# A graph layer's edge work on TensorE, split over halves of the array

## The chip, the cores and the metric

One core of a Trainium2 chip runs the whole program. Its engines work side by side: TensorE (PE in the rows, with the loading of weights listed apart as PEld), VectorE (DVE), ScalarE (ACT), GpSimd (POOL) and SyncE (SP), which only starts transfers. They wait for each other through semaphores. The metric is the time of one execution on the device in microseconds.

## The reference

A graph with 6250 nodes of 64 features and 206,250 edges, sorted by destination. Every edge takes a key and a value of its source, a query of its destination and a projection of its own 64 features, forms four scores (heads of 16), and adds its weighted value to its destination. The sum is added to x and normalised.

```
Qh = (x @ Wq.T + bq).reshape(n, H, D); Kh, Vh alike        # H = 4, D = 16
Ee = (edge_attr @ We.T + be).reshape(-1, H, D)
score = (Kh[src] * Qh[dst] * (1.0 / np.sqrt(D)) * Ee).sum(-1)
score = jnp.exp(jnp.clip(score, -5.0, 5.0))
msg = Vh[src] * score[..., None]
wV = jax.ops.segment_sum(msg, dst, num_segments=n)
out = _layernorm(x + wV.reshape(n, H * D))
```

## The kernel before

**Setup.** TensorE computes k, v and q of all nodes; k and v go to a table in device memory (`kv_table`), q to another (`q_table`), as three bfloat16 parts whose sum is the float32 value. The q products of the setup (L379) take 128 columns of weights and 64 moving columns each.

**The loop.** The edges are cut into tiles of 128, and eight tiles make a group (T = 8, four pairs); there are 202 groups, and a slot (0 to 3) is the group's number modulo four. Four groups are called a turn here; the loop's body is one turn. Since the edges are sorted, all destinations of a group lie in a window of 64 nodes (W).

For a group, **SP** loads the edges' features (64 features of an even tile in the first 64 partitions, of the odd tile in the last 64), the destinations, the q rows of the window (twice, once for each half of the partitions, with zeros in the other half's columns) and source numbers. **GpSimd** gathers k and v of the sources with one indirect transfer for each tile (L263). The last tiles of a group are not gathered so: two of eight in slots 0 and 2, one of eight in slots 1 and 3, six of 32 in a turn. **TensorE** fetches them with one-hot matrices.

**TensorE's order** for the step of group g (`step`, L678) is written out by hand: edge products of the next group (`multiply_edges`: a bias matmul of 512 columns, then four of 128 by 128, one for a pair of tiles, against a matrix with We twice on its diagonal), its q (`fetch_q`: four pairs by three parts), a gather for the first one-hot tile of the group after that (`gather_x`: 14 matmuls of 448 columns), the turning of the next group's gathered x (`turn_x`), the sums of group g's messages per destination (`sum_messages`: eight matmuls of 64 by 64), the projection of the turned x to k and v (`project`), and a second gather where a group has two such tiles. A float32 matmul is run as two parts, so four of them show as eight in the trace.

**VectorE** (`step`, L819) multiplies k by q (kq), adds the former group's sums to acc, multiplies by the edge products (kqe), sums the heads, clips, makes one-hots for a tile ahead, selects and sums a gathered x (x_sel, xg_sb), waits for ScalarE's exponential, makes the messages (msg), and selects and makes one-hots once more. kq of a group waits until ScalarE has copied the projection's result from PSUM into kv (`pe_kv_made`).

**ScalarE** makes the one-hots of the destinations, the exponential, and two copies for each group: the turned x (L754) and the projected k and v (L761).

Of the kernel before, what the change touches and what calls it, by code (L numbers as in the profile page):

```python
# [24 lines left out]
T = 8  # L25
# [20 lines left out]
PE_BEFORE = (0, 2, 3, 5)  # L46
PE_EACH = 6
PE_SKIPPED = PE_BEFORE[PE_FROM]
Q = PE_EACH * ITERS - PE_SKIPPED
QROWS = Q // 3  # L50
# [3 lines left out]
assert BLOCK * V >= N and QROWS * 3 == Q and QROWS <= P  # L54


def gnn_kernel(nc, xT, x_nodes, x_blocks, w_kvq, We_t, be_row, src_tab, src_rows, src_cols, dst_tab,
               dst_rows, dst_first, attr, out):
    ctx = ExitStack()
    with ctx:  # L60
# [12 lines left out]
        r_table = nc.dram_tensor("r_table", [1, Q * P], F32, kind="Internal").ap()  # L73
# [9 lines left out]
        xg_t_sb = sb("xg_t_sb", [P, 2, P], F32)  # L83
# [9 lines left out]
        be_sb = sb("be_sb", [P, T, F], BF16)  # L93
        we_sb = sb("we_sb", [P, 2 * F], F32)
        idx = sb("idx", [P, SLOTS, T], I32)
        kv = sb("kv", [P, SLOTS, T, 2 * F], F32)
        q_win = sb("q_win", [P, SLOTS, 2, 3, F], BF16)
# [8 lines left out]
        be_f = sb("be_f", [P, F], F32, first)  # L106
        be_rest = sb("be_rest", [P, F], F32, first)
        be_parts = sb("be_parts", [P, 3, F], BF16, first)
# [25 lines left out]
        turn_bank = ps("turn_bank", [P, 4, P], F32)  # L134
        sum_ps = ps("sum_ps", [P, 4, P], F32)
# [4 lines left out]
        kv_banks = [ee_ps[0], ee_ps[1], qe_ps[0], qe_ps[1]]  # L140
        q_banks = [turn_bank, sum_ps, xg_banks[0]]

        def bank(b, n):
            return b[:].rearrange("p a b -> p (a b)")[:, 0:n]
# [89 lines left out]
        pe_kv_made = sem("pe_kv_made")  # L234
        window_moved = sem("window_moved")
        pass_sems = range(attr_loaded[0].num, window_moved.num + 1)
        assert len(pass_sems) == 6 * SLOTS + 26
# [4 lines left out]
        def pe_tiles(g, slot):  # L242

            return 0 if isinstance(g, int) and not PE_FROM <= g < PE_END else 2 - slot % 2
# [8 lines left out]

        def gathered(slot, turn):
# [3 lines left out]
            return turn * (T - 2 + slot % 2) + pool_tiles(slot, slot)  # L258
# [10 lines left out]
        with nc.Block() as block:  # L269
            @block.sync  # L270
            def _(sp):
# [9 lines left out]
                sp.dma_start(be_f[:, :], be_row.to_broadcast([P, F])).then_inc(be_loaded, 16)  # L281
# [10 lines left out]
                sp.wait_ge(consts_zeroed, 3)  # L292
                sp.dma_start(we_sb[0:F, 0:F], We_t).then_inc(we_loaded, 16)
                sp.dma_start(we_sb[F:2 * F, F:2 * F], We_t).then_inc(we_loaded, 16)
# [11 lines left out]
                sp.wait_ge(we_loaded, 16 * 2)  # L306
# [3 lines left out]
            def _(pool):  # L310
# [4 lines left out]
                pool.memset(we_sb[:, :], 0.0).then_inc(consts_zeroed, 1)  # L315
                pool.memset(be_sb[:, :, :], 0.0).then_inc(consts_zeroed, 1)
                pool.memset(q_win[:, :, :, :, :], 0.0).then_inc(consts_zeroed, 1)
# [5 lines left out]
                pool.memset(xg_t_sb[:, :, :], 1.0).then_inc(consts_zeroed, 1)  # L323
# [17 lines left out]
                for part in range(3):  # L341
                    row = slice(32 * part, 32 * part + 1)
                    pool.tensor_copy(be_sb[row, :, :], be_parts[row, part:part + 1, :].to_broadcast([1, T, F]))\
                        .then_inc(be_step, 1)
                    pool.wait_ge(be_step, 5 + part)
# [190 lines left out]
        with nc.Fori(0, passes) as this_pass:  # L536
            with nc.Block() as block:
                @block.sync
                def _(sp):
                    def load(g, i, slot):  # L540
# [11 lines left out]
                        sp.dma_start(q_win[0:W, slot, 0, :, :], rows).then_inc(q_loaded[slot], 16)  # L552
                        sp.dma_start(q_win[W:2 * W, slot, 1, :, :], rows).then_inc(q_loaded[slot], 16)
# [7 lines left out]
                    def load_next(g, i, slot):  # L561
# [5 lines left out]
                        if not (isinstance(g, int) and g < PE_FROM + SLOTS):  # L567
                            sp.wait_ge(src_onehot_made, first_q(i - 1, slot) + (2 - slot % 2))
                        sp.sem_inc(loads_begun, 1)
                        sp.wait_ge(ee_made, g - SLOTS + 1)  # L570
                        sp.wait_ge(dst_squared, g - SLOTS + 1)
                        sp.wait_ge(qe_made, g - SLOTS + 1)
# [38 lines left out]
                def _(pe):  # L611
                    def multiply_edges(g, i, slot):
# [3 lines left out]
                        if not (isinstance(g, int) and g < 2):  # L616
                            pe.wait_ge(kqe_made, g - 1)
                        ee = bank(ee_ps[slot % 2], n * P)

                        pe.matmul(ee, ones[:, :], be_sb[:, 0:2 * n, :].rearrange("p t f -> p (t f)"),  # L620
                                  start=True, stop=False)
                        for k in range(n):
                            mm = pe.matmul(ee[:, k * P:(k + 1) * P], attr_sb[:, slot, k * P:(k + 1) * P],  # L623
                                           we_sb[:, :], start=False, stop=(k == n - 1))
                        mm.then_inc(ee_made, 1)

                    def fetch_q(g, i, slot):
# [4 lines left out]
                        if not (isinstance(g, int) and g < 2):  # L632
                            pe.wait_ge(kq_made, g - 1)
# [5 lines left out]
                        mm.then_inc(qe_made, 1)  # L639
# [38 lines left out]
                    def step(g, i, j):  # L678
# [12 lines left out]
                        if turned:  # L691
                            project(g + 1, j + 1)
# [346 lines left out]
```

## Time and profile before

| | us |
|---|---|
| runs shown, median (lowest to highest) | 1712.15 (1711.58 to 1713.38) |
| profiled execution, its own time | 1711.82 |
| its span in the trace | 1710.0 |
| TensorE busy | 1647.4 |
| VectorE busy | 1318.7 |
| GpSimd busy | 1264.3 |
| ScalarE busy | 949.8 |

Busy time counts what an engine does and not what it waits for between two instructions, so GpSimd's gaps between gathers are not in it. A matmul's duration in the trace is longer than its step to the next one, since matmuls overlap; what a stretch of TensorE costs is therefore read from start to start.

### The profile page before, as it was taken

Reading aid. Unit: us, or ns where it says so; the run is one execution under the profiler, and the core shown is the slowest. Engines: PE = TensorE matmul, PEld = TensorE weight load, DVE = VectorE, ACT = ScalarE, POOL = GpSimd, SP = SyncE. Lnnn points to the kernel's source line nnn. Section 1 sums busy time; section 2 is a strip of 40 time slices with the busy share of each in tenths; the row PEclk is TensorE's granted clock in tenths of the full one; section 3 lists DMA queues with packets and bytes.
Section 4 is the critical chain, followed back from the end, with each engine's and each line's share of the span. In section 5 each row is a group of like instructions: output and inputs, shape, how many; then the busy total and the mean of one; then the engine's idle time right before and its main releaser. Section 6 shows DMA issues by size and latency. Waiting matters only on the chain. (4 is left out here: it accounts for less than half of the span.)

```text
span 1710.0 us, 47292 instructions
## 1 busy us (share of the span) xinstructions
PE 1647.4 (96%) x13048; PEld 1477.5 (86%) x13048; DVE 1318.7 (77%) x2199; ACT 949.8 (56%) x2857; POOL 1264.3 (74%) x1347
## 2 busy tenths in 40 slices
PE   5499999999999999999999999999999999999995
PEld 5388888888898898888888888888888988888884
DVE  7377877877877877878778778778778778778786
ACT  3355555655655655655555556556556556555554
POOL 5577777777777777777777777777777777777774
PEclk8699999999999999999999999999999999999997
DMA  9455455454554454544554555554555545445541
GB/s 295 132 145 133 133 143 133 133 143 133 135 138 137 136 134 136 139 133 132 144 133 132 144 134 133 143 134 134 138 137 136 133 138 139 133 131 145 134 121 60
DMA packets 198911, 236.04 MB, mean 138 GB/s; under 512 B 96759, under 2 KB 123197, under 8 KB 198701
## 3 DMA queue, kind: packets, MB, share of 16 engines
q1 hardware_dynamic: 156812, 149.57, 30.1%
q0 software_dynamic: 42080, 86.26, 20.9%
q8 instruction: 8, 0.13, 0.0%
q14 instruction: 11, 0.08, 0.0%
HBM read 228.28 MB, written 7.38 MB: 138 GB/s over the span
## 5 line engine op out<-in xcount | busy, mean ns | idle before, releaser
L263 POOL DMA_INDIRECT kv<-kv_table,idx x1315 | 1247.7, 949 | 416.6 <-issue 388.1
L657 PE MATMUL xg_bank<-x_hi,src_onehot 128*128 128x448 f32 x2079 | 787.6, 379 | 5.2 <-DVE src_onehot L789 5.2
L658 PE MATMUL xg_bank<-x_lo,src_onehot 128*128 128x448 f32 x2079 | 761.2, 366 | 0.0
L728 ACT ACTIVATE distance<-iota_w,dst_neg 128x64 f32<-128x64 f32 x1612 | 428.6, 339 | 0.0
L657 PEld LDWEIGHTS xg_bank<-x_hi,src_onehot 128*128 128x128 f32 x2079 | 392.5, 189 | 33.2 <-DVE src_onehot L789 5.4
L658 PEld LDWEIGHTS xg_bank<-x_lo,src_onehot 128*128 128x128 f32 x2079 | 393.1, 189 | 27.2
L754 ACT COPY xg_t_sb<-turn_bank 64x256 f32<-64x256 f32 x198 | 61.7, 312 | 616.9 <-PE turn_bank L668 615.3
L801 DVE SCALAR_TENSOR_TENSOR x_sel<-iota_v,src_block,xg_bank 128x448 f32<-128x448 f32 x297 | 202.0, 680 | 249.5 <-PE xg_bank L658 241.8
L789 DVE TENSOR_TENSOR src_onehot<-r_row,xg_bank 128x896 fp32r<-128x896 f32 x297 | 320.0, 1078 | 26.0 <-DMA r_row<-r_table 26.0
L646 PE MATMUL sum_ps<-onehot,msg 128*64 128x64 f32 x3224 | 225.3, 223 | 8.2 <-DVE msg L846 8.2
L646 PEld LDWEIGHTS sum_ps<-onehot,msg 128*64 128x64 f32 x3224 | 209.7, 138 | 17.1 <-DVE msg L846 8.9
L623 PEld LDWEIGHTS ee_ps<-we_sb,attr_sb 128*128 128x128 f32 x1612 | 214.8, 194 | 6.5
L623 PE MATMUL ee_ps<-we_sb,attr_sb 128*128 128x128 f32 x1612 | 214.1, 276 | 0.0
L807 DVE TENSOR_REDUCE xg_sb<-x_sel 128x64 f32<-128x448 f32 x297 | 184.2, 620 | 10.3
L636 PE MATMUL qe_ps<-q_win,onehot_t 128*128 128x128 bf16 x2418 | 168.6, 220 | 2.4 <-DMA q_win<-q_table 1.7
L826 DVE TENSOR_TENSOR kq<-kv,qe_ps 128x512 f32<-128x512 f32 x202 | 137.9, 683 | 29.2 <-ACT kv L761 24.3
L714 ACT ACTIVATE dst_square<-dst_row,minus_row 128x512 f32<-128x512 int32 x202 | 143.7, 711 | 25.4 <-DMA dst_row<-dst_rows 25.4
L636 PEld LDWEIGHTS qe_ps<-q_win,onehot_t 128*128 128x128 bf16 x2418 | 152.8, 98 | 5.1 <-DMA q_win<-q_table 2.8
L835 DVE TENSOR_REDUCE sum_ps<-kqe 128x32 f32<-128x512 f32 x202 | 140.1, 694 | 6.9
L846 DVE TENSOR_TENSOR msg<-kv,sum_ps 128x512 f32<-128x512 f32 x202 | 136.9, 678 | 1.0 <-ACT sum_ps L751 1.0
L832 DVE TENSOR_TENSOR kqe<-kq,ee_ps 128x512 f32<-128x512 f32 x202 | 135.5, 671 | 0.3 <-issue 0.3
L739 ACT ACTIVATE onehot<-distance 128x512 f32<-128x512 f32 x202 | 127.5, 631 | 10.4
(117 smaller groups left out, 934.9 us busy)
## 6 DMA issues: line engine op xcount, KB each, us to landing
attr_sb<-attr SPq DMA_DIRECT2D x201, 256.0 KB
dst_row<-dst_rows SPq DMA_DIRECT2D x402, 128.0 KB
kv<-kv_table,idx POOLq DMA_INDIRECT x1315
r_row<-r_table SPq DMA_DIRECT2D x99, 128.0 KB
q_win<-q_table SPq DMA_DIRECT2D x404, 24.0 KB
r_row<-r_table SPq DMA_DIRECT2D x99, 64.0 KB
idx<-src_tab SPq DMA_DIRECT2D x206, 4.0 KB, 4.1
kv_table<-kv_stage SPq DMA_DIRECT2D x7, 448.0 KB, 3.9
```

What stands on the lines that cost most here:

```text
L263: pool.indirect_dma_start(out=kv[:, slot, t, :], out_offset=None, in_=kv_table, in_offset=bass.IndirectOffsetOnAxis(ap=idx[:, slot, t:t + ...
L623: mm = pe.matmul(ee[:, k * P:(k + 1) * P], attr_sb[:, slot, k * P:(k + 1) * P], we_sb[:, :], start=False, stop=(k == n - 1))
L636: mm = pe.matmul(bank(qe_ps[slot % 2], n * P)[:, k * P:(k + 1) * P], onehot_t[:, slot % 2, k * P:(k + 1) * P], q_win[:, slot, :, s, :], st ...
L646: mm = pe.matmul(sum_ps[0:F, slot % 2, 0:W], msg[:, slot % 2, t, :], onehot[:, slot, t, :], start=(t == 0), stop=(t == n - 1))
L657: pe.matmul(xg, src_onehot[:, parity, u, :], x_hi[:, u, :], start=(u == 0), stop=False)
L658: mm = pe.matmul(xg, src_onehot[:, parity, u, :], x_lo[:, u, :], start=False, stop=(u == U - 1))
L714: act.activation(dst_square[:, 0:n], dst_row[:, slot, 0:n], ACT.Square, bias=minus_row[:, ds(g, 1)]).then_inc(dst_squared, 1)
L728: made = act.activation(distance[:, t, :], iota_w[:, :], ACT.Square, bias=dst_neg[:, ds(g, 1), t:t + 1].rearrange("p o t -> p (o t)"))
L789: dve.tensor_tensor(src_onehot[:, parity, :, :], r_row[:, slot, k:k + 1, :].to_broadcast([P, U, P]), node_of[parity].unsqueeze(2).to_broad ...
L801: dve.scalar_tensor_tensor(out=x_sel[:, :, :].rearrange("p f v -> p (f v)"), in0=iota_v[:, :], scalar=src_block[:, ds(q, 1)], in1=bank(xg_ ...
L807: dve.tensor_reduce(xg_sb[:, j % 2, k, :], x_sel[:, :, :], AX_X, ALU.add).then_inc(x_summed, 1)
L835: dve.tensor_reduce(score[:, 0:n * H], kqe[:, 0:n, :].rearrange("p t (h d) -> p (t h) d", d=D), AX_X, ALU.add).then_inc(score_summed, 1)
```

## The change

Four things, all in the loop.

1. Edge products, q and projection use the array's first and last 64 rows apart: one matmul with 64 rows for the even tile and one for the odd tile, each with 64 moving columns (128 for the projection), where one of 128 rows stood before. Their results lie in two PSUM banks, one for each half. The zeros in We's diagonal matrix and in the q window go away. The projection's bias becomes a matmul of its own.
2. The sums of even tiles go to the first 64 columns of the array, those of odd tiles to the last; VectorE adds both to acc, in two instructions. In TensorE's order edge products and q move from the start of the step to behind the sums.
3. One transposition turns the gathered x of two tiles.
4. Seven of 32 tiles instead of six are fetched by TensorE: two in slots 0 to 2, one in slot 3. Since seven is odd, the loop's body becomes two turns.

```diff
-PE_BEFORE = (0, 2, 3, 5)
-PE_EACH = 6
+PE_OF = (2, 2, 2, 1)
+PE_BEFORE = (0, 2, 4, 6)
+PE_EACH = sum(PE_OF)
...
-        ee_ps = [ps(f"ee_ps{i}", [P, T, F], F32) for i in range(2)]
-        qe_ps = [ps(f"qe_ps{i}", [P, T, F], F32) for i in range(2)]
+        edge_ps = [ps(f"edge_ps{i}", [P, 2, 2, PAIRS, F], F32) for i in range(2)]
...
-                        pe.matmul(ee, ones[:, :], be_sb[:, 0:2 * n, :].rearrange("p t f -> p (t f)"),
-                                  start=True, stop=False)
+                        halves = [slice(half * W, (half + 1) * W) for half in range(2)]
+                        for half in range(2):
+                            pe.matmul(edge_ps[slot % 2][:, half, 0, 0:n, :], ones[halves[half], :],
+                                      be_sb[halves[half], 0:n, :], start=True, stop=False)
                         for k in range(n):
-                            mm = pe.matmul(ee[:, k * P:(k + 1) * P], attr_sb[:, slot, k * P:(k + 1) * P],
-                                           we_sb[:, :], start=False, stop=(k == n - 1))
-                        mm.then_inc(ee_made, 1)
+                            for half in range(2):
+                                mm = pe.matmul(edge_ps[slot % 2][:, half, 0, k, :],
+                                               attr_sb[halves[half], slot, k * P:(k + 1) * P],
+                                               we_sb[halves[half], :], start=False, stop=(k == n - 1))
...
                             for s in range(3):
-                                mm = pe.matmul(bank(qe_ps[slot % 2], n * P)[:, k * P:(k + 1) * P],
-                                               onehot_t[:, slot % 2, k * P:(k + 1) * P], q_win[:, slot, :, s, :],
-                                               start=(s == 0), stop=(s == 2))
+                                for half in range(2):
+                                    rows = slice(half * W, (half + 1) * W)
+                                    mm = pe.matmul(edge_ps[slot % 2][:, half, 1, k, :],
+                                                   onehot_t[rows, slot % 2, k * P:(k + 1) * P], q_win[rows, slot, s, :],
+                                                   start=(s == 0), stop=(s == 2))
...
-                            mm = pe.matmul(sum_ps[0:F, slot % 2, 0:W], msg[:, slot % 2, t, :],
-                                           onehot[:, slot, t, :], start=(t == 0), stop=(t == n - 1))
+                            half = slice(t % 2 * F, (t % 2 + 1) * F)
+                            mm = pe.matmul(sum_ps[half, slot % 2, 0:W], msg[:, slot % 2, t, :],
+                                           onehot[:, slot, t, :], start=(t < 2), stop=(t >= n - 2))
...
-                        for n in range(k):
-                            mm = pe.matmul(turn_bank[0:F, n, :], xg_sb[:, j % 2, n, :], ident[:, :], start=True, stop=True)
-                        mm.then_inc(x_turned, 1)
+                        pe.transpose(turn_bank[:, 0, :], xg_sb[:, j % 2, :, :].rearrange("p k f -> p (k f)"), ident[:, :])\
+                          .then_inc(x_turned, 1)
...
-                        for n in range(pe_tiles(g, j % SLOTS)):
-                            mm = pe.matmul(turn_bank[:, 2 + n, :], xg_t_sb[:, n, :], w_sb[:, 0:2 * F], start=True, stop=True)
-                        mm.then_inc(kv_projected, 1)
+                        for n, half in enumerate(halves):
+                            pe.matmul(turn_sum[:, n, 3, :], ones[half, :], b_kv[half, :], start=True, stop=False)
+                        for n, half in enumerate(halves):
+                            pe.matmul(turn_sum[:, n, 3, :], xg_t_sb[half, :], w_half[half, :], start=False, stop=True)\
+                              .then_inc(kv_projected, 1)
...
+                    def add_odd_sums(g, slot, nodes):
+
+                        dve.wait_ge(acc_added, 2 * g + 1)
+                        dve.tensor_tensor(acc[:, nodes], acc[:, nodes], sum_ps[F:2 * F, slot % 2, 0:W],
+                                          ALU.add).then_inc(acc_added, 1)
```

In the setup, GpSimd's clearing of four tiles and its three copies of the bias rows give way to seven small operations that make the bias rows of both halves, on up to 192 columns where 64 were.

TensorE, the step of one group with two one-hot tiles ahead, before (from the turning to the first matmuls of the gather; `ee_ps` are the edge products, `qe_ps` is q):

```order
L668 MATMUL turn_bank<-ident,xg_sb 64x128 x2
L646 MATMUL sum_ps<-onehot,msg 64x64 x8
L675 MATMUL turn_bank<-w_sb,xg_t_sb 128x128 x2
L620 MATMUL ee_ps<-be_sb,ones 128x512
L623 MATMUL ee_ps<-we_sb,attr_sb 128x128 x4
L631 REGISTER_ALU
L636 MATMUL qe_ps<-q_win,onehot_t 128x128 x12
L652 ISA
L654 REGISTER_ALU
L657 MATMUL xg_bank<-x_hi,src_onehot 128x448
L658 MATMUL xg_bank<-x_lo,src_onehot 128x448
```

And the same place now (`edge_ps` holds both, `turn_sum` holds the sums, the turned x and the projection):

```order
L696 MATMUL turn_sum<-ident,xg_sb 128x128
L675 MATMUL turn_sum<-onehot,msg 64x64 x8
L644 MATMUL edge_ps<-be_sb,ones 128x256 x2
L648 MATMUL edge_ps<-we_sb,attr_sb 128x64 x8
L658 REGISTER_ALU
L663 MATMUL edge_ps<-q_win,onehot_t 128x64 x24
L704 MATMUL turn_sum<-b_kv,ones 128x128 x2
L706 MATMUL turn_sum<-w_half,xg_t_sb 128x128 x2
L681 ISA
L683 REGISTER_ALU
L686 MATMUL xg_bank<-x_hi,src_onehot 128x448
```

Edge products and q, which stood behind the projection, now stand between the sums and the projection, with twice the matmuls.

VectorE, from kq to the clipping of a group, before:

```order
L826 TENSOR_TENSOR kq<-kv,qe_ps 128x512
L811 ISA
L811 TENSOR_LOAD base_i
L811 ISA x2
L816 ISA
L816 TENSOR_TENSOR acc<-acc,sum_ps 64x64
L832 TENSOR_TENSOR kqe<-kq,ee_ps 128x512
L835 TENSOR_REDUCE sum_ps<-kqe 128x32
L839 TENSOR_SCALAR sum_ps<-sum_ps 128x32
```

And now:

```order
L866 TENSOR_TENSOR kq<-kv,edge_ps 128x2x4x64
L844 ISA
L844 TENSOR_LOAD base_i
L844 ISA x2
L849 ISA
L849 TENSOR_TENSOR acc<-acc,turn_sum 64x64
L872 TENSOR_TENSOR kqe<-kq,edge_ps 128x2x4x64
L855 REGISTER_ALU
L856 TENSOR_TENSOR acc<-acc,turn_sum 64x64
L877 TENSOR_REDUCE turn_sum<-kqe 128x32
L881 TENSOR_SCALAR turn_sum<-turn_sum 128x32
```

A second addition into acc stands between kqe and the summing of the heads.

## Rows read from the trace of the kernel before

**Rows 1.** The page's busy line: us, share of the span, instructions.
```profile
PE 1647.4 (96%) x13048; PEld 1477.5 (86%) x13048; DVE 1318.7 (77%) x2199; ACT 949.8 (56%) x2857; POOL 1264.3 (74%) x1347
```

**Rows 2.** TensorE's timeline, bias matmul, 47 turns apart: start, us, engine, line.
```profile
130.29 0.39 PE L620 MATMUL ee_ps<-be_sb,ones 128*128 128x512 bf16 x1
...
1647.97 0.39 PE L620 MATMUL ee_ps<-be_sb,ones 128*128 128x512 bf16 x1
```

**Rows 3.** GpSimd's groups by line: busy, mean ns, idle before and its releasers.
```profile
L263 POOL DMA_INDIRECT kv<-kv_table,idx x1315 | 1247.7, 949 | 416.6 <-issue 388.1 <-DVE msg L846 23.2 <-DMA kv_table<-kv_stage 5.3
```

**Rows 4.** TensorE's timeline over parts of two groups in the loop's middle.
```profile
813.25 0.65 PE L668 MATMUL turn_bank<-ident,xg_sb 128*64 128x128 f32 x4
813.74 1.09 PE L646 MATMUL sum_ps<-onehot,msg 128*64 128x64 f32 x16
814.76 0.71 PE L675 MATMUL turn_bank<-w_sb,xg_t_sb 128*128 128x128 f32 x4
815.31 0.38 PE L620 MATMUL ee_ps<-be_sb,ones 128*128 128x512 bf16 x1
815.53 1.05 PE L623 MATMUL ee_ps<-we_sb,attr_sb 128*128 128x128 f32 x8
816.42 0.83 PE L636 MATMUL qe_ps<-q_win,onehot_t 128*128 128x128 bf16 x12
817.06 0.45 PE L657 MATMUL xg_bank<-x_hi,src_onehot 128*128 128x448 f32 x1
...
819.78 0.37 PE L658 MATMUL xg_bank<-x_lo,src_onehot 128*128 128x448 f32 x1
820.08 0.43 PE L668 MATMUL turn_bank<-ident,xg_sb 128*64 128x128 f32 x2
820.35 1.10 PE L646 MATMUL sum_ps<-onehot,msg 128*64 128x64 f32 x16
821.38 0.49 PE L675 MATMUL turn_bank<-w_sb,xg_t_sb 128*128 128x128 f32 x2
821.63 0.45 PE L657 MATMUL xg_bank<-x_hi,src_onehot 128*128 128x448 f32 x1
...
824.37 0.36 PE L658 MATMUL xg_bank<-x_lo,src_onehot 128*128 128x448 f32 x1
824.57 0.39 PE L620 MATMUL ee_ps<-be_sb,ones 128*128 128x512 bf16 x1
```

**Rows 5.** Two windows: us, busy (instructions) of PE, PEld, DVE, ACT, POOL; PE's clock.
```profile
19.00:30.00 11.00, 11.00 (x102) 11.00 (x100) 8.84 (x19) 5.93 (x12) 4.56 (x5) 1.00 1.07 342
1694.00:1698.00 4.00, 4.00 (x35) 4.00 (x34) 3.50 (x8) 1.53 (x4) 0.00 (x0) 0.50 0.00 0
```

**Rows 6.** Instructions of two lines: duration min/median/max, first and last start, shape.
```profile
L379 PE MATMUL turn_bank<-w_sb,xT_sb x42: 222/275/276, 19.3 to 30.1; 128*128 128x64 f32 x42
...
L911 PEld LDWEIGHTS xg_bank<-ident,acc x16: 217/219/222, 1696.2 to 1698.1; 64*128 64x128 f32 x16
```

**Rows 7.** VectorE's timeline over parts of two groups.
```profile
816.00 0.69 DVE L826 TENSOR_TENSOR kq<-kv,qe_ps 128x512 f32<-128x512 f32 x1 [0.22 <-ACT kv L761]
816.90 0.21 DVE L816 TENSOR_TENSOR acc<-acc,sum_ps 64x64 f32 x1 [0.21 <-issue]
817.04 0.67 DVE L832 TENSOR_TENSOR kqe<-kq,ee_ps 128x512 f32<-128x512 f32 x1
...
818.58 1.08 DVE L789 TENSOR_TENSOR src_onehot<-r_row,xg_bank 128x896 fp32r<-128x896 f32 x1
819.58 0.68 DVE L846 TENSOR_TENSOR msg<-kv,sum_ps 128x512 f32<-128x512 f32 x1
...
825.31 0.68 DVE L801 SCALAR_TENSOR_TENSOR x_sel<-iota_v,src_block,xg_bank 128x448 f32<-128x448 f32 x1
...
826.56 0.68 DVE L846 TENSOR_TENSOR msg<-kv,sum_ps 128x512 f32<-128x512 f32 x1
```

**Rows 8.** TensorE's waits: line, waited for, us in total, times, longest.
```profile
PE sum_ps L646 <- DVE msg L846: 8.2, 4, 2.3
```

More of the change, by code:

```diff
@@ L139, in gnn_kernel, with edge_pairs, by_half @@
         node_of = [b[:, 3, F * V - 3 * P:F * V - 3 * P + U] for b in xg_banks]
-        kv_banks = [ee_ps[0], ee_ps[1], qe_ps[0], qe_ps[1]]
+        edge_banks = [edge_ps[i][:, half, :, :, :].rearrange("p a k f -> p a (k f)")
+                      for half in range(2) for i in range(2)]
+        kv_banks = edge_banks
         q_banks = [turn_bank, sum_ps, xg_banks[0]]
         def bank(b, n):
-            return b[:].rearrange("p a b -> p (a b)")[:, 0:n]
+            return b[:, :, :].rearrange("p a b -> p (a b)")[:, 0:n]
+        def edge_pairs(slot, what, n):
+            return edge_ps[slot % 2][:, :, what, 0:n // 2, :]
+        def by_half(a):
+            return a.rearrange("p (k h) f -> p h k f", h=2)
         def kv_part(c, half):
@@ L242, in pe_tiles @@
         def pe_tiles(g, slot):
-            return 0 if isinstance(g, int) and not PE_FROM <= g < PE_END else 2 - slot % 2
+            return 0 if isinstance(g, int) and not PE_FROM <= g < PE_END else PE_OF[slot]
         def pool_tiles(g, slot):
@@ L257, in gathered @@
                 return sum(pool_tiles(t * SLOTS + slot, slot) for t in range(turn + 1))
-            return turn * (T - 2 + slot % 2) + pool_tiles(slot, slot)
+            return turn * (T - PE_OF[slot]) + pool_tiles(slot, slot)
         def gather(pool, g, slot, first=0, end=T):
@@ L340, in _ @@
                 pool.wait_ge(be_step, 4)
[L341 to L345, printed above, removed]
+                pool.tensor_tensor(part_row[:, :], ident[:, 0:3], ident[:, F:F + 3], ALU.add).then_inc(be_step, 1)
+                pool.wait_ge(be_step, 5)
+                pool.tensor_scalar(be_rows[:, 0, :], be_parts[:, 0, :], part_row[:, 0:1], None, ALU.mult).then_inc(be_step, 1)
+                pool.tensor_scalar(be_rows[:, 1, :], be_parts[:, 1, :], part_row[:, 1:2], None, ALU.mult).then_inc(be_step, 1)
+                pool.wait_ge(be_step, 7)
+                pool.tensor_tensor(be_rows[:, 0, :], be_rows[:, 0, :], be_rows[:, 1, :], ALU.add).then_inc(be_step, 1)
+                pool.wait_ge(be_step, 8)
+                pool.tensor_scalar(be_rows[:, 1, :], be_parts[:, 2, :], part_row[:, 2:3], None, ALU.mult).then_inc(be_step, 1)
+                pool.wait_ge(be_step, 9)
+                pool.tensor_tensor(be_sb[:, :, :], be_rows[:, 0:1, 0:F].to_broadcast([P, PAIRS, F]),
+                                   be_rows[:, 1:2, 0:F].to_broadcast([P, PAIRS, F]), ALU.add).then_inc(be_step, 1)
+                pool.tensor_tensor(b_kv[:, :], be_rows[:, 0, F:3 * F], be_rows[:, 1, F:3 * F], ALU.add).then_inc(be_step, 1)
+                pool.wait_ge(be_step, 11)
                 pool.wait_ge(idx_first, 16 * SLOTS)
@@ L690, in step @@
                         sum_messages(g, j)
+                        if not last:
+                            multiply_edges(g + 1, i + (j + 1) // SLOTS, (j + 1) % SLOTS)
+                            fetch_q(g + 1, i + (j + 1) // SLOTS, (j + 1) % SLOTS)
                         if turned:
@@ L698, in _ @@
                     for g in range(SLOTS):
-                        step(g, 0, g)
-                    with nc.Fori(1, ITERS - 1, engines=[pe.engine], hint_back_edge=True) as i:
-                        for j in range(SLOTS):
-                            step(i * SLOTS + j, i, j)
+                        step(g, 0, g, 0)
+                    with nc.Fori(0, (ITERS - 2) // 2, engines=[pe.engine], hint_back_edge=True) as two:
+                        for h in range(2):
+                            for j in range(SLOTS):
+                                step(two * (2 * SLOTS) + ((h + 1) * SLOTS + j), two * 2 + (h + 1), j, (h + 1) % 2)
                     for g in range((ITERS - 1) * SLOTS, G):
-                        step(g, g // SLOTS, g % SLOTS)
+                        step(g, g // SLOTS, g % SLOTS, g // SLOTS % 2)
                 @block.scalar
@@ L1014 @@
     src_tab = np.ascontiguousarray(src_tiles.transpose(0, 2, 1))
-    pe_src = np.concatenate([src_tiles[g, T - 2 + g % 2:] for g in range(PE_FROM, PE_END)])
-    src_cols = np.ascontiguousarray(pe_src.T)
+    pe_src = np.zeros((QROWS * 3, P), src.dtype)
+    pe_src[:Q] = np.concatenate([src_tiles[g, T - PE_OF[g % SLOTS]:] for g in range(PE_FROM, PE_END)])
+    src_cols = np.ascontiguousarray(pe_src[:Q].T)
     src_rows = pe_src.reshape(QROWS, 3 * P)
```

143 lines of the change are left out of this document (76 added, 67 removed).

## The prediction

> **What bounds the kernel now.** I read the page's busy line first [rows 1]: TensorE is busy for 96% of the span, VectorE for 77%, GpSimd for 74%, ScalarE for 56%. That alone does not say that TensorE is the only bound, so I read the loop next. The two rows of [rows 2] are the same place of the loop 47 turns apart (a turn is four groups): (1647.97 - 130.29) / 47 = 32.29 us a turn. GpSimd's gathers say the second thing [rows 3]: 1315 gathers at 0.949 us with 388.1 us of issue gaps between them are (1247.7 + 388.1) / 1315 = 1.244 us each, and 26 of them (32 tiles less 6) make 32.3 us. So two engines are full: TensorE's order and GpSimd's gathers both fill the turn. A gain needs both to shrink. GpSimd gets 25 gathers a turn, which puts a floor at 25 x 1.244 = 31.1 us. The rest is about TensorE's turn, and about whether VectorE can still follow.
>
> [Rows 4] give TensorE's terms, from start to start: bias 0.22, edge products 0.89 for 8 parts (0.111 each; a float32 product runs as two parts), q 0.64 for 12, a gather 2.94, the turning 0.27 or 0.49, sums 1.03 for 16 parts, projection 0.25 or 0.55. One thing is not in any part: the last matmul of a gather takes 0.20 up to the next start when 128-column work follows (824.37 to 824.57), but 0.30 when 64-column work follows (819.78 to 820.08). A change of width costs about 0.10.
>
> **The change part by part.**
>
> *Gathers.* One more per turn on TensorE: +2.94. One fewer on GpSimd.
>
> *Turning.* Instead of two or four parts there is one matmul of 128 columns. Two parts take 0.27 [rows 4], so I take 0.13: it saves 0.14 or 0.36 a group, about 0.3 on average.
>
> *Sums.* Sixteen parts as before, but neighbours use the two column halves. The 1.03 of [rows 4] holds a width change of 0.10; the rest is 0.93. Bounds: 0.93 if the halves run in turn, 0.47 if they run side by side. I take 0.47.
>
> *Edge products.* This is where I expect the gain to stay away. Each 128x128 product becomes two with 64 rows and 64 moving columns: half the moving columns, but twice the products and twice the weight loads, each still 128 columns wide. The trace has a place that shows what a load costs when the moving side is short: the q projection in the setup, 128 weight columns and 64 moving ones [rows 5, 6]. In its window of 11.00 us at clock 1.00 stand 100 loads, 0.110 us each, and matmuls of half the columns did not shorten this step below the 0.111 of the edge products. So the load is the limit, and halving the columns buys nothing. Fewer rows do not seem to shorten a load either: the transpositions at the end load 64 rows by 128 columns at 4.00 / 34 = 0.118 us each, though at clock 0.50 and in another form [rows 5, 6]. So the edge products take 8 x 0.111 = 0.89 if the two row halves load side by side, and 16 x 0.111 = 1.78 if they load in turn. I take 0.89: no gain, no loss. The low end, if half the rows also halved the load, is 0.45.
>
> The Trainium skill, "TensorE: Matmul & The Clock Gate", section "LDWEIGHTS (loading the stationary operand)", says that a load's time goes with its columns and not with its rows. This speaks against the change, and the trace agrees as far as it goes (0.110 and 0.118 us for 128 columns). By that rule the edge products stay at 0.89; without it they would be 0.45, which is the first rival below.
>
> *Bias.* Two matmuls of 256 columns for one of 512: 0.11 side by side, 0.22 in turn; taken 0.11.
>
> *q.* Twenty-four of 64 columns for twelve of 128. The 0.64 of [rows 4] becomes 0.32 side by side, 0.64 in turn, and 1.28 if each keeps the 0.053 of now; taken 0.32.
>
> *Projection.* A bias product of 128 bfloat16 columns is added (0.05, as one q product now), and the loads of the two halves pair up: 2 x 0.111. Taken 0.28 for either kind of group, instead of 0.25 or 0.55. In turn it is 0.55.
>
> *Width changes.* Now the order goes full array, column halves (sums), row halves (edges, q, projection), full array: three changes a group instead of two. Each costs the 0.10 above and a first load that nothing hides (0.05, half a load's 0.110). Two of them, into the sums and into the row halves, stand inside the stretch that matters below: 0.30. The low end is nothing.
>
> The Trainium skill, "TensorEngine Tiling (Array Packing)", section "Key Properties", says both things: tiles load and multiply in parallel, and a change of the tiling mode drains the engine. The 0.30 against 0.20 agrees with the second; no row of this trace shows the first, since no two halves are used here.
>
> *The move.* The heavy point is where edge products and q now stand: behind the sums and ahead of the projection. Call this stretch S, from the start of the sums to the end of the projection. With the values above S = 0.30 + 0.47 + 0.11 + 0.89 + 0.32 + 0.28 = 2.37. S cannot start before VectorE's msg of this group is done, and VectorE's kq of the next group cannot start before S is over, because the projection's result has to be copied into kv. So a turn is four times S plus what lies between, and between them the longer of two paths counts:
>
> TensorE's path: two gathers, the turning and a width change, 0.10 + 5.88 + 0.13 = 6.11; in the one group of four that has only one tile ahead, 3.17.
>
> VectorE's path, from [rows 4, 7]: projection over (815.31) to kq (816.00) 0.69; kq to the end of the clipping (818.58) 2.58; the second addition into acc 0.10 (from 0.07, half of the 0.14 between acc and kqe, to 0.21); a one-hot 1.00 (818.58 to 819.58); a selection with its sum 1.25 (825.31 to 826.56); msg and the start of the sums 0.73 (0.68, and a start 0.05 behind its end; 819.58 to 820.35 allows 0.09). All together 6.35; without the one-hot 5.35; without the selection 5.10.
>
> By the four groups of a turn, the longer path is 6.35, 6.35, 6.11 (the group without the one-hot, where TensorE is longer) and 5.10 (the group without the selection, where TensorE needs 3.17 and then waits for 1.9). Sum 23.9. Before, almost no such wait exists: TensorE waited for msg 4 times, 8.2 us in all [rows 8].
>
> Turn: 23.9 + 4 x 2.37 = 33.4 us, against 32.29 now: +1.1. Over the 49 turns of the loop that is +54 us.
>
> *Setup and end.* GpSimd's setup has eleven small operations before and eleven after, on up to three times the columns; it sat idle for 5.3 us behind them until kv_table was stored [rows 3], and that idle time hides them. If not, up to +5. Taken 0. The extra addition at the very end costs 0.2.
>
> The profiled run took 1711.8 us (span 1710.0), the median of the runs shown is 1712.15, so nothing has to be shifted: 1711.8 + 54 = 1766 us.
>
> **The rivals.**
>
> *Faster.* If S is shorter than 2.1 the turn falls below 32.29, since 23.9 + 4 x 2.1 = 32.3. That happens if a load of 64 rows takes half the time (edge products 0.45, S = 1.93, turn 31.6), or if most of the width changes cost nothing and q and projection fit better than thought. For it: halves of the array working side by side is a gain in every other part, and the stretch is only 0.27 above the point of balance. Against it: [rows 5]. Price: 49 x (31.6 - 32.29) = -34, so 1678 us; the floor by GpSimd is 49 x (31.1 - 32.29) = -58, so 1654.
>
> *Halves in turn.* Nothing overlaps. S = 0.30 + 0.93 + 0.22 + 1.78 + 0.64 + 0.50 = 4.37, the turn 41.4, the time 1711.8 + 49 x 9.1 = 2158 us. Half of this is more likely than all of it: the two parts of one half's float32 product stand next to each other in the order, so the other half's load may start only behind them, one and a half loads per part pair instead of one. Then the edge products are 1.33 and the projection 0.45, S is 3.0, the turn 35.9 and the time 1889. For it: no row here shows two loads at once. Against it: all loads here use the same rows of the array, so none could.
>
> *Balance.* S near 2.1 by accident, or one turn's gain eaten by the other's loss: 1705 to 1715.
>
> **How the numbers follow.** A difference under 0.2% (3.4 us) can't be told from none. My forecast (side by side, load-bound, tied through msg) 0.45, with 1730 to 1815 as its own range (S from 2.2 to 2.6, and 0.1 either way on VectorE's path); of it 0.03 falls on the faster side and 0.02 within. Faster 0.35, of which 0.03 within. In turn, in part or whole, 0.17. Balance 0.03. So faster 0.35, same 0.08, slower 0.57. The range must reach into both rivals: 1663, near the floor, to 1905, which holds the partly serial case and leaves out the fully serial one.
>
> **What would show it.** Right: edge products near 0.9 us a group from start to start, with loads of the two halves overlapping; sums near 0.5 and q near 0.35; TensorE waiting for msg ahead of the sums once in four groups for about 1.9 us, some 90 us in all; GpSimd now waiting for msg, about 2 us a turn; ScalarE's kv copy releasing kq in nearly every group. Wrong: edge products near 0.45 or 1.8, or kq starting without a wait for the kv copy, since then the tie through S is not what sets the turn.

## The result and the profile after

The changed kernel takes 1809.91 us (median of 8 runs, 1807.21 to 1816.37) against 1712.03 us before (8 runs, 1711.47 to 1713.53): 1.0573 times the time, 95% interval 1.0560 to 1.0587. The forecast was 1766 with a range from 1663 to 1905. The direction and the mechanism came out as forecast, and the size was 44 us short. The profiled execution took 1811.37 us, with a span of 1809.5.

The page's busy line and the gathers' group after, which answer to [rows 1] and [rows 3]:

```profile
PE 1621.8 (90%) x18014; PEld 1435.1 (79%) x18014; DVE 1451.3 (80%) x2549; ACT 944.0 (52%) x2857; POOL 1218.1 (67%) x1298
...
L282 POOL DMA_INDIRECT kv<-kv_table,idx x1266 | 1200.6, 948 | 544.9 <-issue 397.2
```

TensorE fell from 96% to 90% of a longer span and GpSimd from 74% to 67%: no engine is full any more, so a chain across engines sets the turn. TensorE's timeline in an undisturbed stretch of the loop (start, us, engine, line, tile, shapes, and in brackets the idle time before it) answers to [rows 4]. The rows marked L675 behind the first gap are the sums of the next three groups, and the three rows from 824.37 on are a projection and the gather behind it:

```profile
806.12 0.27 PE L696 MATMUL turn_sum<-ident,xg_sb 128*128 128x128 f32 x1
806.32 0.69 PE L675 MATMUL turn_sum<-onehot,msg 128*64 128x64 f32 x16
806.93 0.28 PE L644 MATMUL edge_ps<-be_sb,ones 64*128 64x256 bf16 x2
807.05 1.00 PE L648 MATMUL edge_ps<-we_sb,attr_sb 64*128 64x64 f32 x16
807.89 0.51 PE L663 MATMUL edge_ps<-q_win,onehot_t 64*128 64x64 bf16 x24
808.24 0.22 PE L704 MATMUL turn_sum<-b_kv,ones 64*128 64x128 bf16 x2
808.30 0.44 PE L706 MATMUL turn_sum<-w_half,xg_t_sb 64*128 64x128 f32 x4
...
813.84 0.69 PE L675 MATMUL turn_sum<-onehot,msg 128*64 128x64 f32 x16 [1.76 <-DVE msg L888]
...
822.44 0.69 PE L675 MATMUL turn_sum<-onehot,msg 128*64 128x64 f32 x16 [0.21 <-DVE msg L888]
...
824.37 0.22 PE L704 MATMUL turn_sum<-b_kv,ones 64*128 64x128 bf16 x2
824.43 0.44 PE L706 MATMUL turn_sum<-w_half,xg_t_sb 64*128 64x128 f32 x4
824.80 0.47 PE L686 MATMUL xg_bank<-x_hi,src_onehot 128*128 128x448 f32 x1
...
831.20 0.69 PE L675 MATMUL turn_sum<-onehot,msg 128*64 128x64 f32 x16 [0.27 <-DVE msg L888]
```

From start to start: sums 0.61, bias 0.12, edge products 0.84, q 0.35, and the projection 0.43 up to the gather (824.37 to 824.80). Sixteen parts of a group's edge products, each with its own load of 128 columns, take 0.84, or 0.0525 each, where eight took 0.89 before. Taken alone, this fits two readings: the halves load and multiply side by side and each part takes 0.105, or they go in turn and half the rows take half the time. The single starts in the trace speak for the first: the parts start in pairs, 2 to 4 ns apart, and from the second pair on the pairs follow each other at 0.112 us. Run 6 below, in which one half works alone for a while, shows the same 0.112 for a part of 64 rows, about as long as a load over all rows took (0.110, [rows 5]).

The Trainium skill, "TensorE: Matmul & The Clock Gate", section "LDWEIGHTS (loading the stationary operand)", says that fewer rows don't shorten a load. The 0.112 of run 6 agrees.

The waits (engine, line, waited for; us in total, times, longest), where [rows 8] had 8.2 us:

```profile
DVE kq L866 <- ACT kv L794: 177.9, 198, 4.5
...
POOL kv L282 <- DVE msg L888: 144.4, 96, 6.4
PE turn_sum L675 <- DVE msg L888: 118.4, 134, 4.1
```

What the forecast had no term for is in four windows over half of a turn (us from the span's start; length; then busy us and instructions of PE, PEld, DVE, ACT, POOL; PE's granted clock; DMA share; GB/s). The first holds the wait of 1.75 us, which stands ahead of the sums of the group whose next group has one one-hot tile:

```profile
774.00:778.00 4.00, 2.25 (x26) 1.81 (x24) 3.94 (x8) 3.04 (x9) 3.08 (x4) 1.00 0.64 191
778.00:780.00 2.00, 2.00 (x40) 1.93 (x36) 1.66 (x3) 0.00 (x0) 1.63 (x2) 0.62 0.48 102
780.00:784.50 4.50, 4.50 (x32) 3.93 (x27) 2.52 (x6) 3.13 (x9) 3.35 (x4) 0.50 0.57 150
784.50:790.00 5.50, 5.42 (x43) 4.67 (x44) 3.79 (x6) 1.07 (x6) 1.52 (x3) 0.93 0.28 66
```

Behind the wait (0.8 to 1.4 us after its end, over the whole loop) the granted clock falls from 1.00 to 0.50 (from 2.4 to 1.2 GHz), though TensorE is busy without a gap by then, and comes back 6.8 us later, in some turns 3.4. This happens in some turns and not in others. In the table, a turn is read from the sums of one group to those four groups on; "undisturbed" is the median of the turns without a clock of 0.50 in them (in run 3 there are only six of them, in run 7 eleven), and the last column counts the stretches at 0.50 that begin between about 120 and 1640 us (in run 8, whose loop ends earlier, 1600 us). The time of run 4 is the median of its three fast executions; a fourth took 1977.12 us.

| kernel | us | turn, undisturbed | turn, mean | at half clock |
|---|---|---|---|---|
| before | 1712.0 | 32.29 | 32.29 | none |
| changed | 1809.9 | 33.27 | 34.12 | 92 us in 15 |
| 1, edges behind the projection | 1684.9 | 31.80 | 31.80 | none |
| 2, edges first | 1713.3 | 32.37 | 32.37 | none |
| 3, sums in one half | 1952.6 | 34.75 | 37.21 | 215 us in 34 |
| 4, filler in the wrong group | 1862.5 | 34.6 | 35.32 | 75 us in 18 |
| 5, filler in the wait | 1764.0 | 33.26 | 33.26 | none |
| 6, half after half | 1919.9 | 35.03 | 36.28 | 123 us in 24 |
| 7, six tiles | 1809.1 | 31.76 | 34.13 | 229 us in 45 |
| 8, 1 and one-hot behind msg | 1650.7 | 30.80 | 30.95 | none |
| 9, six tiles with filler | 1714.7 | 32.1 (the first 23: 31.77) | 32.2 | none |

### The profile page after: what moved, and what is told of

The parts are those of the page before. It is cut to its first block and busy times, and to the rows that moved or that the text cites. A ratio compares the mean times of both kernels' runs of the same rounds, so it can differ in the third digit from the quotient of the medians.

```text
span 1809.5 us, 57795 instructions
## 1 busy us (share of the span) xinstructions
PE 1621.8 (90%) x18014; PEld 1435.1 (79%) x18014; DVE 1451.3 (80%) x2549; ACT 944.0 (52%) x2857; POOL 1218.1 (67%) x1298
## 5 line engine op out<-in xcount | busy, mean ns | idle before, releaser
L686 PE MATMUL xg_bank<-x_hi,src_onehot 128*128 128x448 f32 x2422 | 923.6, 381 | 16.6 <-DVE src_onehot L822 10.2
L687 PE MATMUL xg_bank<-x_lo,src_onehot 128*128 128x448 f32 x2422 | 900.7, 372 | 0.0
L866 DVE TENSOR_TENSOR kq<-kv,edge_ps 128x512 f32<-128x512 f32 x202 | 138.7, 686 | 184.2 <-ACT kv L794 177.9
L675 PEld LDWEIGHTS turn_sum<-onehot,msg 128*64 128x64 f32 x3224 | 111.4, 138 | 173.2 <-DVE msg L888 159.8
L675 PE MATMUL turn_sum<-onehot,msg 128*64 128x64 f32 x3224 | 139.6, 229 | 119.7 <-DVE msg L888 118.4
L648 PE MATMUL edge_ps<-we_sb,attr_sb 64*128 64x64 f32 x3224 | 212.6, 274 | 0.0
L648 PEld LDWEIGHTS edge_ps<-we_sb,attr_sb 64*128 64x128 f32 x3224 | 207.2, 197 | 0.0
L752 ACT ACTIVATE onehot_t<-dst_square 128x512 bf16<-128x512 f32 x202 | 127.3, 630 | 24.9 <-PE edge_ps L663 1.9
L888 DVE TENSOR_TENSOR msg<-kv,turn_sum 128x512 f32<-128x512 f32 x202 | 136.8, 677 | 1.0 <-ACT turn_sum L784 1.0
L877 DVE TENSOR_REDUCE turn_sum<-kqe 128x32 f32<-128x512 f32 x202 | 137.5, 681 | 0.0
L872 DVE TENSOR_TENSOR kqe<-kq,edge_ps 128x512 f32<-128x512 f32 x202 | 135.4, 670 | 0.0
```

What stands on the lines that cost most here:

```text
L648: mm = pe.matmul(edge_ps[slot % 2][:, half, 0, k, :], attr_sb[halves[half], slot, k * P:(k + 1) * P], we_sb[halves[half], :], start=False, ...
L675: mm = pe.matmul(sum_ps[half, slot % 2, 0:W], msg[:, slot % 2, t, :], onehot[:, slot, t, :], start=(t < 2), stop=(t >= n - 2))
L686: pe.matmul(xg, src_onehot[:, parity, u, :], x_hi[:, u, :], start=(u == 0), stop=False)
L687: mm = pe.matmul(xg, src_onehot[:, parity, u, :], x_lo[:, u, :], start=False, stop=(u == U - 1))
L866: dve.tensor_tensor(by_half(kq[:, 0:n, :]), by_half(kv[:, slot, 0:n, 0:F]), edge_pairs(slot, 1, n), ALU.mult).then_inc(kq_made, 1)
L877: dve.tensor_reduce(score[:, 0:n * H], kqe[:, 0:n, :].rearrange("p t (h d) -> p (t h) d", d=D), AX_X, ALU.add).then_inc(score_summed, 1)
```

## The experiments

The theory after the first look: the undisturbed turn is what the forecast's sum says (the chain msg, sums, edge products, q, projection, kv copy, kq), and TensorE's wait in the one-tile group costs a second time, since it takes the clock down. The rivals: the split halves cost what the trace does not show, or the clock falls for another reason.

**1. The edge products and q behind the projection.** They now belong to the group after next, so the chain no longer holds them.

```diff
-                        if not last:
-                            multiply_edges(g + 1, ...)
-                            fetch_q(g + 1, ...)
                         if turned:
                             project(g + 1, j + 1)
+                        if not isinstance(g, int) or g + 2 < G:
+                            multiply_edges(g + 2, ...)
+                            fetch_q(g + 2, ...)
```

> The changed kernel, but edge products and q of the group after next stand behind the projection, in the same stretch of row halves, so no change of width is added; all else as changed. Theory (the tie: msg, then the stretch S of sums, edges, q and projection, then kq): S falls from 2.25 to about 0.95 us, TensorE's own path becomes the longer one between, the turn falls from 33.3 to about 31.1 to 31.4 us (GpSimd's 25 gathers make 31.1), TensorE hardly waits for msg, the clock stays at full speed: 1655 to 1670 us. Rival (the seventh tile and the second addition overload VectorE, or the halves themselves cost time): the place in the order matters little, 1780 us or more.

Measured: 1684.86 us, ratio 0.9838 (0.9822 to 0.9854), 1.6% under before, turn 31.80, no half clock. So it is the place of the edge products, not the split, that made the change slower. It stays 15 us above the expected range, and its waits say why:

```profile
DVE x_sel L835 <- PE xg_bank L687: 91.5, 101, 1.8
DVE src_onehot L823 <- PE xg_bank L687: 83.0, 98, 0.9
PE turn_sum L675 <- DVE msg L889: 47.3, 77, 2.7
```

TensorE still waits for msg, because VectorE has put a one-hot that needs the gather's last matmul ahead of msg, and waits for that gather. Run 8 takes this up.

**2. The edge products and q at the start of the step**, where they stood before, with the halves and the seventh tile kept.

```diff
                         last = isinstance(g, int) and g + 1 == G
+                        if not last:
+                            multiply_edges(g + 1, ...)
+                            fetch_q(g + 1, ...)
...
                         sum_messages(g, j)
-                        if not last:
-                            multiply_edges(g + 1, ...)
-                            fetch_q(g + 1, ...)
```

> The changed kernel, but edge products and q of the next group stand at the start of the step again, ahead of the first gather, as before the change. Theory (tie through S): as the run with them behind the projection, less two more changes of width a group at 0.1 to 0.2 us each: turn about 32.0 us, 1690 to 1710 us. Rival (VectorE overloaded, or the halves cost): 1780 us or more.

Measured: 1713.27 us, ratio 1.0005 (0.9995 to 1.0014), turn 32.37, no half clock. Between run 2 and the changed kernel only the move differs, and it is worth 97 us: about 44 in the undisturbed turn (49 times 0.90), 46 in turns with a fallen clock (run 5), and some 6 in the last groups of the loop. In the old order the rest of the change gains nothing. The time is 3 us above the expected range. Run 2's turn is 0.57 longer than run 1's, by the order alone; no run splits that further.

**3. All sums in the first 64 columns**, one addition into acc instead of two.

```diff
-                            half = slice(t % 2 * F, (t % 2 + 1) * F)
-                            mm = pe.matmul(sum_ps[half, slot % 2, 0:W], ..., start=(t < 2), stop=(t >= n - 2))
+                            mm = pe.matmul(sum_ps[0:F, slot % 2, 0:W], ..., start=(t == 0), stop=(t == n - 1))
```

> The changed kernel, but all eight sums of a group go to the first 64 columns of the array, and the second addition into acc is gone with them. Theory (tie through S): the sums take 0.46 us longer a group, all of it inside S, four times a turn: +1.85 less up to 0.4 for VectorE's lost addition, turn 34.7 to 35.1 us, 1870 to 1900 us. Rival (VectorE overloaded): its path is 0.1 us shorter a group, 1790 to 1800 us.

Measured: 1952.62 us, ratio 1.1387 (1.1355 to 1.1419). TensorE's timeline:

```profile
914.43 1.15 PE L674 MATMUL turn_sum<-onehot,msg 128*64 128x64 f32 x16
915.51 0.28 PE L644 MATMUL edge_ps<-be_sb,ones 64*128 64x256 bf16 x2
```

The sums take 1.08 against 0.61, so the column halves run side by side too; the 1.08 is close to the 1.03 that all sums in one half took before ([rows 4]). The undisturbed turn, 34.75, is as expected. The time is 53 us above the expectation, and the clock accounts for it: 34 stretches at 0.50 make the mean turn 37.21.

**4 and 5. Work in the wait.** Twelve bias matmuls whose results are written over afterwards stand ahead of the sums, about 1.4 us of them. In run 4 the condition picked the step whose group *after next* has one tile; TensorE does not wait there. Run 5 picks the step with the wait.

```diff
                             turn_x(g + 1, i, j + 1)
+                        if turned == 1:          # run 4: if ahead == 1
+                            pe.wait_ge(kqe_made, g)
+                            for _ in range(12):
+                                pe.matmul(edge_ps[(j + 1) % 2][:, 0, 0, :, :], ones[:, :], be_sb[:, :, :], ...)
                         sum_messages(g, j)
```

> The changed kernel with twelve matmuls added (256 columns each, about 1.3 us in all) ahead of the sums in the one group of four where TensorE waits longest (1.8 us); they write where the next edge products will begin anew, so nothing else changes. Theory (the waits let the clock fall): the granted clock stays at 1.00 through the loop, the turn stays at 33.3 us, the stretches at half speed go: about 1768 us. Rival (the narrow work lowers the clock): 0.95 as now, 1805 to 1815 us.

Measured: 1862.47 us, ratio 1.0872 (1.0851 to 1.0894), some 95 us above what was expected. The filler missed the wait, so the run doesn't test the theory as meant: it made the turn 1.3 us longer, and the wait stayed (1.96 us), as did the falls of the clock. It does show that more work in every turn does not by itself keep the clock up.

> The changed kernel with the same twelve matmuls (1.40 us in the run before), now ahead of the sums of slot 2, where the trace shows the wait of 1.76 us; the run before had them in slot 1, where TensorE does not wait. Theory (the waits let the clock fall): the granted clock stays at 1.00 through the loop, the turn stays at 33.3 us, the stretches at half speed go: 1765 to 1772 us. Rival (narrow work lowers the clock): half-speed stretches stay, 1805 to 1815 us.

Measured: 1763.98 us, ratio 1.0299 (1.0283 to 1.0315). The loop in one window, in the changed kernel:

```profile
130.00:1650.00 1520.00, 1417.63 (x15787) 1251.56 (x15783) 1251.97 (x2181) 813.55 (x2487) 1049.21 (x1113) 0.97 0.50 129
```

And in run 5:

```profile
130.00:1650.00 1520.00, 1471.83 (x16737) 1299.86 (x16737) 1282.38 (x2241) 836.50 (x2556) 1079.46 (x1142) 1.00 0.51 133
```

The granted clock is 1.00 throughout, the undisturbed turn is unchanged (33.26 against 33.27), and 45.9 us are gone. TensorE does 12 useless matmuls more in each turn and the kernel is faster. With run 4, where the same filler stands elsewhere and the clock still falls, this shows that the wait causes the falls; they cost 46 us. The rival, that the narrow work itself lowers the clock, is out: run 5 has the same narrow matmuls, and so have runs 1, 2 and 8, in whose turns TensorE never waits longer than 0.7 us and the clock stays at 1.00.

**6. All products of the first half, then all of the last.**

```diff
-                        for k in range(n):
-                            for half in range(2):
+                        for half in range(2):
+                            for k in range(n):
```

> The changed kernel, but the edge products of the first 64 rows are all issued ahead of those of the last 64 rows, instead of alternating. Theory (halves overlap only where neighbours in the order use different halves, and a load is what limits): the 16 parts step at 0.111 us, 1.78 us instead of 0.84, all inside S: turn 33.3 + 4 x 0.94 = 37.0 us at full clock, 1990 us or more. Rival (TensorE pulls the other half's loads ahead by itself, or the two parts' overlap has another cause): unchanged, 1805 to 1815 us.

Measured: 1919.89 us, ratio 1.122 (1.1202 to 1.1237): between the two expectations, so both missed. TensorE's timeline:

```profile
808.45 1.17 PE L648 MATMUL edge_ps<-we_sb,attr_sb 64*128 64x64 f32 x13
809.36 0.20 PE L663 MATMUL edge_ps<-q_win,onehot_t 64*128 64x64 bf16 x1
809.46 0.27 PE L648 MATMUL edge_ps<-we_sb,attr_sb 64*128 64x64 f32 x1
809.47 0.20 PE L663 MATMUL edge_ps<-q_win,onehot_t 64*128 64x64 bf16 x1
...
809.69 0.53 PE L663 MATMUL edge_ps<-q_win,onehot_t 64*128 64x64 bf16 x18
810.05 0.22 PE L704 MATMUL turn_sum<-b_kv,ones 64*128 64x128 bf16 x1
```

Edge products and q together take 1.60 (808.45 to 810.05) against 1.19. Thirteen parts took 0.91, 0.070 each: more than side by side (0.0525), less than in turn (0.105). The single starts, read by the order of issue, say how: at first one half works alone and its parts follow each other at 0.112 us (808.51, 808.62, 808.74, 808.85); from 808.85 on the other half's parts start in between, when five of the first eight have started; and from 809.36 on q products start between the edge products that stand ahead of them in the order. So the halves still overlap, but the last half's first part starts about 0.4 us late. The undisturbed turn is 1.76 longer, four times 0.44, close to four times the 0.41 seen here; turns at half clock make up the rest.

**7 and 9. Six tiles in the changed order, without and with filler.** Two groups of a turn then have one tile, and so two waits.

```diff
-PE_OF = (2, 2, 2, 1)
-PE_BEFORE = (0, 2, 4, 6)
+PE_OF = (2, 1, 2, 1)
+PE_BEFORE = (0, 2, 3, 5)
```

> The changed kernel with six tiles of 32 on TensorE as before (two in slots 0 and 2, one in 1 and 3), all else as changed. Theory (two bounds: the tie and GpSimd's gathers): the tie alone would give 2 x 6.1 + 2 x 5.1 + 4 x 2.25 = 31.4 us, GpSimd's 26 gathers 32.3 to 32.5 us, so the turn is GpSimd's: 1712 to 1730 us, more only if the waits let the clock fall. Rival (the halves and the second addition cost by themselves): 1750 us or more.

Measured: 1809.07 us, ratio 1.0563 (1.0547 to 1.0579), 79 us above the expected range, with the falls of the clock that it named as the exception. With a gather of 2.94 us less in each turn the kernel takes as long as the changed one. TensorE's timeline:

```profile
811.95 0.69 PE L675 MATMUL turn_sum<-onehot,msg 128*64 128x64 f32 x16 [1.73 <-DVE msg L888]
...
827.83 0.69 PE L675 MATMUL turn_sum<-onehot,msg 128*64 128x64 f32 x16 [1.81 <-DVE msg L888]
```

The loop in one window, with the clock third from the end:

```profile
130.00:1650.00 1520.00, 1353.04 (x15094) 1189.54 (x15096) 1163.34 (x2051) 806.09 (x2492) 1093.75 (x1160) 0.92 0.48 129
```

The undisturbed turn is 31.76, but with two waits of 1.8 us there are three times as many stretches at half clock as with one: 45 against 15. Run 9 adds the filler of run 5 to both waits.

> Six of 32 tiles on TensorE in the changed order, as in the run before with six tiles, with twelve bias matmuls of 256 columns put into both one-tile groups between the turning and the sums (they write a bank that is cleared afterwards, so nothing else changes). Without them that kernel's undisturbed turn was 31.75 us, but 45 stretches at half the clock made the mean 34.13 and the time 1809. Theory (the two waits of 1.75 us a turn are all that takes the clock down): no half-clock stretch in the loop, turn 31.8 until GpSimd's 26 gathers (32.3 to 32.5 us) bind, so 1690 to 1715 us. Rival (the clock falls for another reason, such as the lower load of this order as a whole): still dips, over 1780 us.

Measured: 1714.72 us, ratio 1.0009 (0.9999 to 1.0019): 94 us off with useless work alone. The same window of run 9:

```profile
130.00:1650.00 1520.00, 1450.33 (x17106) 1276.32 (x17105) 1230.04 (x2174) 855.98 (x2646) 1149.51 (x1216) 1.00 0.51 136
```

No half clock is left. The turn is 31.77 for the first 23 turns, and 32.1 to 33.0 after that, where GpSimd's 26 gathers of 1.250 us (32.5) have used up their lead.

**8. Run 1 with the second one-hot behind msg** on VectorE.

```diff
-                        if pe_tiles(g + 2, (j + 2) % SLOTS) == 2:
-                            make_src_onehot(g + 2, i, j + 2, 1, odd)
...
                                           ALU.mult).then_inc(msg_made, 1)
+                        if pe_tiles(g + 2, (j + 2) % SLOTS) == 2:
+                            make_src_onehot(g + 2, i, j + 2, 1, odd)
```

> The version with edges and q behind the projection, and VectorE's second one-hot moved from ahead of msg to behind it. In that version's trace VectorE waits about 0.8 us for a gather to end, makes the one-hot, selects and makes msg while TensorE does one gather, so TensorE waits for msg by 0.2 us a group and 0.9 us a turn in all. Theory (the chain gather, selection, msg, sums is what remains above the 31.2 us of GpSimd): TensorE's wait for msg goes, the turn falls from 31.8 to 31.2 us: 1652 to 1662 us. Rival (VectorE is simply full): the one-hot is late behind msg instead, 1680 to 1690 us.

Measured: 1650.66 us, ratio 0.9641 (0.9628 to 0.9654): the fastest of all, and 1 us under the expected range. TensorE's wait for msg:

```profile
PE turn_sum L675 <- DVE msg L887: 21.5, 18, 7.4
```

Of the 21.5 us, 18.1 are four waits behind 1590 us, where the loop ends. Up to there it is 3.4, in run 1 37.4 (from 130 to 1630 us).

Two of GpSimd's gathers late in the loop:

```profile
1400.46 0.94 POOL L282 DMA_INDIRECT kv<-kv_table,idx  x1 [0.30 <-issue]
1401.71 0.95 POOL L282 DMA_INDIRECT kv<-kv_table,idx  x1 [0.30 <-issue]
```

So the wait is nearly gone from the turns. The turn is 30.80 for 33 turns, set by TensorE, and then mostly 31.0 to 31.6, as GpSimd's 25 gathers of 1.25 us (31.25), which follow each other without a further pause from 100 us on, have used up their lead and bind. Both engines are full again, as in [rows 1 to 3], at a turn that is 1.3 us shorter.

## Why the prediction was right, and where its size was off

- *The halves run side by side.* Right, for columns and rows: runs 3 and 6. The rival "halves in turn" is out, and something like its milder form appears only when the order of the halves is changed (run 6).
- *The terms.* Edge products 0.84 for a forecast of 0.89; bias 0.12 for 0.11; q 0.35 for 0.32; sums 0.61 for 0.47 and half of the two width changes' 0.30; the projection 0.43 for 0.28 and the 0.10 that the forecast gives to the change behind it. The other half of the 0.30 shows nowhere: bias and edge products take 0.96 together, and the forecast had 1.00 without it. So S is 2.25 for 2.37, still above the 2.1 under which the rival "faster" begins, and no load is half-priced (that rival's edge products of 0.45).
- *The chain through S.* Right: taking the edge products out of it (run 1), or putting them back where they were (run 2), makes it 125 or 97 us faster. The undisturbed turn is 33.27 for the forecast 33.4. That this is so close is in part luck: four times S is 0.5 us less than forecast, and what lies between is 0.4 more (24.3 for 23.9). kq waited for the kv copy in 198 of 202 groups, and TensorE for msg once in four groups for 1.76 us (forecast 1.9). These waits of 1.7 to 1.8 add up to 86 us, for a forecast of 90. The total of 118.4 holds two things more: 18 us of waits around 0.2, which the forecast's own paths of 6.35 and 6.11 imply in two groups of four, and 14 us in the last four groups, which also held the 8.2 us of before. GpSimd waits 144.4 us, 2.9 a turn, for a forecast of 2.
- *49 turns of 33.4.* This is the mis-sized term. It takes every turn at the full clock, as in [rows 2], and counts the wait of 1.9 us once, as idle time. In some turns the wait took the clock to half, and such a turn was 1.4 to 3.1 us longer: 46 us in all by run 5, whose 1764.0 is what the forecast's 1766 describes. Even these 2 us are partly luck: 0.13 us less in each of 49 turns is 6 us, and the last five groups take 5 us more (34.4 in run 5, 29.6 before), where the forecast saw 0.2. The clock was the step to ask about: the forecast made a new wait of 1.9 us in every turn and priced it as idle time alone. The trace of before held a hint, in the four waits of [rows 8], which all stand at the loop's end. The first of them in TensorE's timeline, and two windows around its end:

```profile
1675.53 1.97 PE L646 MATMUL sum_ps<-onehot,msg 128*64 128x64 f32 x16 [2.32 <-DVE msg L846]
...
1672.00:1675.20 3.20, 1.21 (x16) 0.85 (x14) 2.47 (x6) 2.94 (x9) 2.29 (x4) 1.00 0.18 45
1675.20:1678.60 3.40, 3.07 (x20) 2.80 (x21) 0.27 (x1) 1.02 (x5) 2.68 (x3) 0.50 0.22 58
```

The clock falls to 0.50 at 1675.2, 0.3 us before this wait ends, and stays there for 3.4 us, though TensorE is busy for most of them.

- *Slips that decide nothing.* "In turn" the projection is put at 0.55 and then added as 0.50, 10 us in 2158. The range of 1730 to 1815 is what S from 2.2 to 2.6 gives alone; 0.1 on VectorE's path would widen it by some 15 us at either end. The 0.110 and 0.118 us of a load are counts in a window; the single loads there start 0.112 and 0.123 us apart. And gathers start 1.249 us apart and not 1.244, so 25 of them make 31.2 us and not 31.1.

The Trainium skill, "TensorE: Matmul & The Clock Gate", section "HAM oscillation — how this bites in real kernels", tells of a kernel whose clock is throttled again by a wait for a transfer in every pass of its loop. The runs here agree that a wait in a loop can take the clock down; here it is a wait of 1.75 us for VectorE, and the clock fell in some turns only: 15 stretches in about 45 turns with one wait, 45 with two.

What stays open is why some turns lose the clock and others don't. The length of the wait doesn't decide it: in the changed kernel it is 1.75 to 1.77 us in either kind. Nor does it look like chance, since the falls follow each other after 34, 102 or 137 us and at no other distance. In run 3, with a wait of 1.83 us and 34 stretches, they mostly follow each other after 37.5 us, and a turn with a fall takes 37.8 there, so each such fall is followed by a wait at nearly the moment of the next. This points to the moment at which the wait comes, but no run moved that moment alone, so it is not shown.

## What to carry to other kernels

Before work is moved, ask which chain across the engines it lands in: the same edge products take 97 us more behind the sums than at the start of the step, and 28 us less behind the projection. And where a change makes a nearly full TensorE wait in every turn of a loop, look at the granted clock by windows: such a wait can cost more than its length, and then even useless matmuls in it can pay.

## What was not expected of the hardware

- Waits of 1.7 to 1.8 us on a TensorE that is busy for 93% (changed kernel) or 88% (run 7) of an undisturbed turn brought the clock to 0.50 behind them in some of the turns. Filling 1.4 of the 1.75 us kept it at 1.00 in runs 5 and 9.
- The halves' overlap depends on the order in which their matmuls are issued: 16 parts take 0.84 us alternating, and with q 0.41 us more when eight of one half stand ahead of eight of the other.
- With the same useful work, a mean clock of 0.92 instead of 1.00 over the loop cost 94 us (runs 7 and 9), or 1.9 us a turn.
